# A cross-attention kernel: the U product as six split products on four 32-row tiles

### What is the reference?

```python
h = _layernorm(x, gamma, beta)
Q = (h @ Wq).reshape(B, NQ, N_HEADS, HEAD_DIM)
K = (context @ Wk).reshape(B, NC, N_HEADS, HEAD_DIM)
V = (context @ Wv).reshape(B, NC, N_HEADS, HEAD_DIM)
attn = jnp.einsum('bihd,bjhd->bhij', Q, K)
attn = jax.nn.softmax(attn, axis=-1) * scale
vals = jnp.einsum('bhij,bjhd->bihd', attn, V).reshape(B, NQ, INNER)
out = vals @ Wo + bo
return x + out
```

### What does the change do?

c_u (the keys in blocks of 32 rows) holds two pairs in one buffer and no longer eight in two. ScalarE rounds it into c_hi and GpSimd makes the rest c_lo, every second step. Every step ScalarE rounds the transposed probabilities p_t into p_hi and GpSimd subtracts to make the rest p_lo; the U product waits for p_lo, and is made of hi*hi, lo*hi and hi*lo for both blocks of keys, six rounds of four matmuls with 32 rows each, in float32r. The transposition waits for p_hi and p_lo of the pair before and no longer for the U product. In the first step of each group the first head of G comes behind the second quad of the last product. The scaled queries are written over x_in, and xn is gone.

```diff
+def has_twice(P):
+    return P % 2 == 0 and P < PAIRS
+def g_ahead(P):
+    return P >= B_STEPS and P % GP > 0
...
-        c_u = [sb(f"c_u{i}", [P128, GP, 2, DC]) for i in range(2)]
+        c_u = sb("c_u", [P128, 2, 2, DC])
+        c_hi = [sb(f"c_hi{i}", [P128, 2, 2, DC], F32R) for i in range(2)]
+        c_lo = [sb(f"c_lo{i}", [P128, 2, 2, DC], F32R) for i in range(2)]
...
+        p_hi = sb("p_hi", [P128, 2, HEADS, BLK], F32R)
+        p_lo = sb("p_lo", [P128, 2, HEADS, BLK], F32R)
...
 # GpSimd
+            def keys_low(it, p, group, buf):
+                wait(pool, c_hi_done, it, p, group)
+                nc.gpsimd.tensor_tensor(c_lo[buf][:, :, :, :], c_u[:, :, :, :], c_hi[buf][:, :, :, :].bitcast(F32),
+                                        ALU.subtract).then_inc(c_lo_done, 1)
+            def probs_low(it, p):
+                wait(pool, p_hi_done, it, p, lambda P: u_count(P + 1, 1))
+                nc.gpsimd.tensor_tensor(p_lo[:, :, :, :], p_t[:, :, :, :], p_hi[:, :, :, :].bitcast(F32),
+                                        ALU.subtract).then_inc(p_lo_done, 1)
...
             def step(it, p):
                 like = step_like(it, p)
+                if has_u(like):
+                    probs_low(it, p)
                 norm_here = has_x(like + 1)
...
                 if norm_here:
                     norm_scale()
+                if has_twice(like):
+                    keys_low(it, p, lambda P: P // 2 + 1, p // 2 % 2)
                 if has_u(like):
...
 # ScalarE
+            def keys_high_u(buf):
+                nc.scalar.activation(c_hi[buf][:, :, :, :], c_u[:, :, :, :], ACT.Copy).then_inc(c_hi_done, 1)
+            def probs_high(it, p):
+                wait(act, pt_done, it, p, lambda P: u_count(P + 1, 1))
+                nc.scalar.activation(p_hi[:, :, :, :], p_t[:, :, :, :], ACT.Copy).then_inc(p_hi_done, 1)
...
             def step(it, p):
                 like = step_like(it, p)
+                if has_u(like):
+                    probs_high(it, p)
...
                 u_whole(it, p, 3)
+                if has_twice(like):
+                    wait(act, c_u_in, it, p, lambda P: 128 * (P // 2 + 1))
+                    keys_high_u(p // 2 % 2)
...
 # VectorE, ahead of the transposition
-                    for c in range(CHUNKS):
-                        wait(dve, u_done[c], it, p, lambda P: u_count(P + 1, 1))
+                    wait(dve, p_hi_done, it, p, lambda P: u_count(P + 1, 1))
+                    wait(dve, p_lo_done, it, p, lambda P: u_count(P + 1, 1))
...
 # TensorE
-                for b in range(2):
+                factors = [(b, keys_part, probs) for b in range(2)
+                           for keys_part, probs in ((c_hi, p_hi), (c_lo, p_hi), (c_hi, p_lo))]
+                for n, (b, keys_part, probs) in enumerate(factors):
                     for c in range(CHUNKS):
                         rows = slice(BLK * c, BLK * c + BLK)
-                        last = nc.tensor.matmul(ps_r[0:DC, U_BANK[c], :], c_u[g][rows, t, b, :],
-                                                p_t[rows, b, :, :], start=(b == 0), stop=(b == 1))
+                        last = nc.tensor.matmul(ps_r[0:DC, U_BANK[c], :], keys_part[g][rows, t, b, :],
+                                                probs[rows, b, :, :], start=(n == 0), stop=(n == 5))
...
                 last_quad(it, p, 0)
-                if like >= B_STEPS:
+                if g_ahead(like):
                     g_head(it, p, 0)
                 last_quad(it, p, 1)
...
-                if like < B_STEPS:
+                if not g_ahead(like):
                     g_head(it, p, 0)
```

More of the change, by code:

```diff
@@ L134, in xattn_kernel @@
     c_dram = ctx_768.rearrange("(g b) k d -> g k b d", b=GSEQ)
-    blk_dram = ctx_768.rearrange("(g t two) (b k) d -> g two b k t d", t=GP, two=2, k=BLK)
+    blk_dram = ctx_768.rearrange("(n t two) (b k) d -> n two b k t d", t=2, two=2, k=BLK)
     xd_dram = x.rearrange("(n t two) s d -> n (two s) t d", t=2, two=2)
@@ L162, in xattn_kernel @@
         x_in = sb("x_in", [P128, GP, DQ])
-        xn = sb("xn", [P128, GP, DQ])
         p_sb = [sb(f"p_sb{i}", [P128, HEADS, NK]) for i in range(2)]
         p_t = sb("p_t", [P128, 2, HEADS, BLK])
+        p_hi = sb("p_hi", [P128, 2, HEADS, BLK], F32R)
+        p_lo = sb("p_lo", [P128, 2, HEADS, BLK], F32R)
         x_res = [sb(f"x_res{i}", [P128, 2, DQ]) for i in range(2)]
@@ L207, in xattn_kernel @@
         u_moved = [sem(f"u_moved{i}") for i in range(2)]
-        c_u_in = [sem(f"c_u_in{i}") for i in range(2)]
+        c_u_in, c_hi_done, c_lo_done = sem("c_u_in"), sem("c_hi_done"), sem("c_lo_done")
         o_stored = [sem(f"o_stored{i}") for i in range(2)]
@@ L220, in xattn_kernel @@
         g_done, g_out, fill_done, fill_out = sem("g_done"), sem("g_out"), sem("fill_done"), sem("fill_out")
-        pt_done = sem("pt_done")
+        pt_done, p_hi_done, p_lo_done = sem("pt_done"), sem("p_hi_done"), sem("p_lo_done")
         xt_done, xt_out = sem("xt_done"), sem("xt_out")
@@ L306, in load_keys, with load_u_keys @@
                 sp.dma_start(c_in[:, :, :], c_dram[group]).then_inc(c_in_done, 16)
-            def load_u_keys(group, buf):
+            def load_u_keys(group):
                 for c in range(CHUNKS):
                     for b in range(2):
-                        sp.dma_start(c_u[buf][BLK * c:BLK * c + BLK, :, b, :], blk_dram[group, c // 2, b]
-                                     ).then_inc(c_u_in[buf], 16)
+                        sp.dma_start(c_u[BLK * c:BLK * c + BLK, :, b, :], blk_dram[group, c // 2, b]
+                                     ).then_inc(c_u_in, 16)
             sp.dma_start(wk_sb, Wk).then_inc(wk_in, 16)
@@ L318, in _ @@
             sp.dma_start(wo_sb, Wo.rearrange("(c p) d -> p c d", p=P128)).then_inc(wo_in, 16)
-            sp.wait_ge(xn_done, GP)
+            sp.wait_ge(xt_done, 1)
             sp.dma_start(x_in[:, :, :], x_dram[1]).then_inc(x_in_done, 16)
@@ L322, in _ @@
             load_keys(1)
-            load_u_keys(0, 0)
-            load_u_keys(1, 1)
+            load_u_keys(0)
             def move_b():
@@ L352, in step @@
                     group = number(sp, it, 2, p // GP + 2)
-                    wait(sp, xn_done, it, p, lambda P: GP * (P // GP + 2))
+                    wait(sp, xt_done, it, p, lambda P: P // GP + 2)
                     sp.dma_start(x_in[:, :, :], x_dram[group]).then_inc(x_in_done, 16)
@@ L358, in step @@
                     load_keys(group)
-                if p % GP == 2 and like >= GP and like // GP + 1 < GROUPS:
-                    group = number(sp, it, 2, p // GP + 1)
-                    for c in range(CHUNKS):
-                        wait(sp, u_done[c], it, p, lambda P: u_count(P, 1))
-                    load_u_keys(group, (p // GP + 1) % 2)
                 if has_rows(like + 2):
@@ L373, in step @@
                     sp.dma_start(o_dram[double], x_res[buf][:, :, :]).then_inc(o_stored[buf], 16)
+                if has_twice(like) and like + 2 < PAIRS:
+                    double = number(sp, it, BODY // 2, p // 2 + 1)
+                    wait(sp, c_lo_done, it, p, lambda P: P // 2 + 1)
+                    load_u_keys(double)
             run(sp, step, last=6)
@@ L393, in norm_scale @@
                 for t in range(GP):
-                    nc.gpsimd.tensor_scalar(xn[:, t, :], x_in[:, t, :], meanvar[:, t, 0:1], rstd[:, t:t + 1],
+                    nc.gpsimd.tensor_scalar(x_in[:, t, :], x_in[:, t, :], meanvar[:, t, 0:1], rstd[:, t:t + 1],
                                             ALU.subtract, ALU.mult).then_inc(xn_done, 1)
@@ L509, in step @@
                     second_half(2)
-                g_from_bank(it, p, 0)
+                if g_ahead(like):
+                    g_from_bank(it, p, 0)
                 if has_last(like) and p % 2 == 0:
@@ L586, in _ @@
             for t in range(GP):
-                nc.vector.tensor_scalar(xn[:, t, :], x_in[:, t, :], meanvar[:, t, 0:1], rstd[:, t:t + 1],
+                nc.vector.tensor_scalar(x_in[:, t, :], x_in[:, t, :], meanvar[:, t, 0:1], rstd[:, t:t + 1],
                                         ALU.subtract, ALU.mult).then_inc(xn_done, 1)
@@ L683, in queries @@
                 for t in range(GP):
-                    last = nc.tensor.transpose(ps_t[:, t * P128:(t + 1) * P128], xn[:, t, :], ident[:, :])
+                    last = nc.tensor.transpose(ps_t[:, t * P128:(t + 1) * P128], x_in[:, t, :], ident[:, :])
                 last.then_inc(xt_done, 1)
@@ L808, in u_product @@
                     return
[L809 to L812, removed]
+                g, t, before = (p - 2) // 2 % 2, p % 2, like - 1
+                if p % 2 == 0:
+                    wait(pe, c_lo_done, it, p, lambda P: P // 2)
+                wait(pe, p_lo_done, it, p, lambda P: u_count(P + 1, 1))
                 wait(pe, g_out, it, p, (lambda P: g_count(P) + 1) if has_g(like) else g_count)
@@ L824, in u_product @@
                 pe.sem_inc(u_begun, 1)
```

(10 more changed lines are left out.)

### What did one profiled run look like?

The page is one execution under the profiler, slowest core; times in us unless marked ns, Lnnn a source line. Parts: engine busy times, 40 slices in busy tenths (PEclk is TensorE's granted clock), DMA queues, the critical chain, the costliest instruction groups (busy, mean ns, idle before and its releaser), DMA issues.

```text
span 664.0 us, 12223 instructions
## 1 busy us (share of the span) xinstructions
PE 628.4 (95%) x3900; PEld 393.9 (59%) x3900; DVE 447.4 (67%) x656; ACT 441.5 (66%) x782; POOL 347.3 (52%) x275
## 2 busy tenths in 40 slices
PE   9997999999999999999999999999999999998776
PEld 8753655566566556656655665665566556654456
DVE  4366686777668677766867776686767668666750
ACT  5666776767767676776767677677767766774540
POOL 1236456465555646565464656557464645644540
PEclk9998999999999999999999999999999999998987
DMA  5403232414233242323324232332423233132221
GB/s 139 104 0 79 70 80 71 101 47 100 64 81 80 64 99 49 97 63 87 80 59 99 56 92 61 89 82 54 99 59 94 56 94 83 34 89 64 64 63 48
DMA packets 107686, 49.73 MB, mean 75 GB/s; under 512 B 31824, under 2 KB 107344, under 8 KB 107664
## 3 DMA queue, kind: packets, MB, share of 16 engines
q1 hardware_dynamic: 107088, 48.92, 30.4%
q10 hardware_dynamic: 576, 0.53, 0.3%
HBM read 19.66 MB, written 4.19 MB: 36 GB/s over the span
## 4 chain that ended last, share of the span: by engine, by line
PE 78%; DVE 10%; issue 6%; ACT 3%; POOL 1%; DVEq 0%; DMA 0%; SPq 0%; POOLq 0%
PE ps_r L829 18%; PE ps_s L777 13%; PE ps_r L671 10%; PE ps_r L672 8%; PE ps_r L673 8%; PE ps_o L671 6%; PE ps_o L673 6%; PE ps_o L672 6%; DVE rowmax L644 3%; DVE p_t L614 2%; ACT u_sb L458 2%; DVE ct_lo L563 2%; DVE p_sb L648 1%; DVE u_sb L622 1%; PE ps_r L873 1%
## 5 line engine op out<-in xcount | busy, mean ns | idle before, releaser
L410 POOL TENSOR_TENSOR p_sb<-p_sb,rowinv 128x1024 f32<-128x1024 f32 x64 | 121.6, 1901 | 180.5 <-DVE rowinv L635 180.5
L421 POOL TENSOR_TENSOR u_sb<-u_all,u_sb 96x512 fp32r<-96x512 f32 x128 | 162.1, 1286 | 81.7 <-ACT u_all L466 80.8
L458 ACT ACTIVATE u_sb<-ps_r 96x512 fp32r<-96x512 f32 x256 | 131.2, 594 | 89.1 <-PE ps_r L829 89.1
L622 DVE TENSOR_TENSOR u_sb<-ps_r,u_sb 96x512 fp32r<-96x512 f32 x128 | 82.1, 681 | 123.1 <-ACT u_sb L458 123.1
L450 ACT ACTIVATE g_sb<-ps_r 128x512 f32<-128x512 f32 x240 | 143.1, 602 | 25.5 <-PE ps_r L673 23.1
L829 PE MATMUL ps_r<-p_t,c_u 32*96 32x512 f32 x1024 | 129.2, 618 | 7.7 <-DVE x_res L605 4.8
L777 PE MATMUL ps_s<-g_sb,h_t 128*64 128x512 f32 x512 | 124.2, 606 | 0.4 <-ACT h_t L443 0.4
L671 PE MATMUL ps_o<-u_sb,b_hi 128*128 128x256 f32 (+1 forms) x396 | 117.1, 296 | 2.0 <-DMA u_sb<-u_sb 2.0
L671 PE MATMUL ps_r<-ct_hi,a_hi 96*128 96x512 f32 x240 | 104.0, 433 | 14.1 <-DVE ct_lo L563 14.1
L502 ACT ACTIVATE p_sb<-p_sb 128x1024 f32<-128x1024 f32 x64 | 67.8, 1059 | 71.9 <-DVE p_sb L648 71.9
L672 PE MATMUL ps_o<-u_sb,b_hi 128*128 128x256 f32 (+1 forms) x396 | 113.1, 286 | 0.0
(11 more groups left out here) (75 smaller groups left out, 633.8 us busy)
## 6 DMA issues: line engine op xcount, KB each, us to landing
u_sb<-u_sb SPq DMA_DIRECT2D x192, 128.0 KB, 2.4
c_u<-in_ctx SPq DMA_DIRECT2D x128, 48.0 KB, 2.0
x_in<-in_x SPq DMA_DIRECT2D x16, 256.0 KB, 2.9
x_res<-in_x SPq DMA_DIRECT2D x32, 128.0 KB, 2.2
out_x<-x_res SPq DMA_DIRECT2D x32, 128.0 KB, 2.2
c_in<-in_ctx SPq DMA_DIRECT2D x16, 192.0 KB, 3.4
g_sb<-in_L_xattn_Wq ACTq DMA_DIRECT2D x1, 512.0 KB, 5.1
g_sb<-in_L_xattn_Wo SPq DMA_DIRECT2D x1, 512.0 KB, 9.5
```

The lines of the kernel that those rows point to most:

```text
L410: nc.gpsimd.tensor_tensor(probs[:, :, :], probs[:, :, :], rowinv[:, :].unsqueeze(2).to_broadcast([P128, HEADS, NK]), ALU.mult).then_inc(p_ ...
L421: nc.gpsimd.tensor_tensor(u_chunk(u_lo, p, c), u_all[n][:, :].rearrange("p (h q) -> p h q", q=BLK), u_chunk(u_hi, p, c).bitcast(F32), ALU. ...
L458: nc.scalar.activation(u_chunk(u_hi, p, c), u_bank(c), ACT.Copy).then_inc(u_hi_done, 1)
L622: nc.vector.tensor_tensor(u_chunk(u_lo, p, c), u_bank(c), u_chunk(u_hi, p, c).bitcast(F32), ALU.subtract).then_inc(u_lo_dve, 1)
```

### How fast was the old version?

| what | value |
|---|---|
| time, median of 3 runs | 666.46 us (666.37 to 666.96) |
| the profiled execution's own time / its span | 665.83 us / 664.0 us |
| granted TensorE clock, mean (200 to 600 us) | 0.986 (1.00) |
| TensorE busy | 628.4 us (95%) |
| VectorE busy | 447.4 us (67%) |
| ScalarE busy | 441.5 us (66%) |
| GpSimd busy | 347.3 us (52%) |
| U product, L829 | 1024 records, 129.2 us busy |
| exponential, L502, 128x1024 | mean 1059 ns, x64 |
| u_all, L466, 96x512 | mean about 620 ns, x128 |
| first matmul of G waits for ct_lo | 14.1 us in 15 waits |

### Did it help?

The edit cost 20.8% of the run time.

The changed kernel takes 806.68 us (median of 4 runs, 803.5 to 810.27) against 666.71 us (median of 4); the ratio is 1.2085, 95% interval 1.2016 to 1.2155. It is slower by 140 us, four times what was forecast (33 us), and outside the range.

The account below looks back on a forecast made before the run. The loop through GpSimd was to replace TensorE as pacesetter: 2.6 us lost when scaling x, 0.8 in two others, 1.4 gained in the ct_lo pair; net 2.0 to 2.3, times 15.5, 31 to 36 us. Expected 700 us, between 680 and 728.

Parts of the forecast that it names:

- TensorE's own gain, 2.9 us per four pairs: On TensorE: U product 0.5 us less per pair, plus 0.91 us hidden once in four pairs; alone some 45 us.
- The wait for ct_lo: On TensorE: g_head waits 0.91 us for ct_lo; moving the first g_head behind a quad hides it once in four pairs.
- the 621 of the forecast: Whole-kernel time in us if TensorE's saving of some 45 us came alone, without the loop through GpSimd.
- The loop through GpSimd: U product, ScalarE's copies, two GpSimd subtractions, next p_lo, next U product: about 9.0 us in pairs that do not scale x.
- these pairs at 9.5 to 9.8 us: Pairs not scaling x: rounding p behind ScalarE's other copies lengthens the loop to 9.5 to 9.8 us in two of three.
- The step that scales x: 11.8 us: GpSimd's work in one piece, 11.6 us, 11.8 with hand-overs, against 9.21 before: 2.6 us lost.
- The length of p_lo, 1.90 us, by the multiplication: On GpSimd: p_lo taken as 1.90 us because it has as many elements as the multiplication L410.
- c_lo outside the scaling step: On GpSimd: c_lo estimated at 1.1 us, but counted only in the scaling pair; the other pairs' loop sum has none.
- The way to the other side: GpSimd subtracts contiguous tiles far quicker, p_lo 1.0 us, c_lo 0.6: TensorE's gain shows, about 648 us; faster given 0.1.

### Why the prediction named the right cause and gave a quarter of the loss

The main cause of the 140 us is that the rest of the probabilities, p_lo, is made on GpSimd between one pair's U product and the next. With the product left as it is, but reading the rounded probabilities twice and not waiting for the rest, the changed kernel takes 666.0 us in place of 806.7. With the rest added to the kernel before and nothing else changed but the rounding that it needs, that kernel goes from 666.2 to 759.8 us. The forecast had this cause and put 33 us on it. Three terms were missing or too small: TensorE's lower clock after its waits (36 us come back when it is kept up), the rest of the keys, c_lo, counted at nothing in every second pair without scaling (63 us come back when it is made one step later, a part of them through the clock), and p_lo's own length (2.36 us, not 1.90). The prediction's steps in turn:

**TensorE's own gain, 2.9 us per four pairs.** Half right. The wait for ct_lo, the rest of the transposed keys, went as was said: with the order of G changed alone the kernel takes 654.3 us in place of 666.9. The U product was put at 0.5 us less per pair; from its start to the scores' start it went from 1.90 us (332.72 to 334.62) to 1.56 (308.54 to 310.10), and the unhindered distances between products went from 9.21 to 8.85, so 0.36. The six rounds do follow one another in 0.23 us, as was taken from the split products of G; but the forecast compared them with the 1.97 us to the end of the last record, which the scores before had not waited for, and left out the 0.16 us that pass at the product's ends (1.56 less six times 0.233). With p_lo not made at all and not waited for, the kernel takes 639.6 us, not the 621 of the forecast.

**The loop through GpSimd** (U product, ScalarE's copies, GpSimd's subtractions, p_lo, next U product). Right in that p_lo on GpSimd decides: TensorE waits 121.7 us for it in all, though GpSimd is busy for only 65% of the span. A loop of dependences does not show as a full engine. But what comes last ahead of p_lo differs from pair to pair. In the pair that scales x it is GpSimd's own work, with one gap of 0.45 us. In the pair whose c_lo waits it is the way through ScalarE's copies and the subtractions. In the other two it is the rounding of the probabilities on ScalarE, 56.5 us of waits in all, and it comes late because it stands behind copies that wait for TensorE's scores and the products of G behind them. The prediction named the place behind the other copies and put these pairs at 9.5 to 9.8 us; they took 12.3 and 11.8, and 10.7 and 10.2 with the clock kept up.

**The step that scales x: 11.8 us.** Measured 12.4. The power, the multiplication, four scalings, c_lo, the two subtractions for U's rest and p_lo stand on GpSimd with no gap but one of 0.45 us, as was reckoned: 308.29 to 320.56 us, or 12.3 us, against 11.6. The gap and p_lo's greater length, 0.9 us together, more than make up the difference.

**The length of p_lo, 1.90 us, by the multiplication.** Mis-sized: 2.36 us. The multiplication reads 1024 elements and 16 repeated ones, the subtraction twice 1024; no run separates this from the other operation and output type. The nearer row was the subtraction for U's rest, 1.27 us for 512 elements. Four times 0.46 is 1.8 us per group, an estimated 28 us in all; no run changed the length alone. The Trainium skill, "GPSIMD Engine Reference", section "Elementwise — side-by-side cycle accounting", gives 4497 ns for a GpSimd addition of 2048 float32 elements and puts it down to the second input; half of that is an estimate of 2.25 us for p_lo, and the trace, with 2.36, agrees.

**c_lo outside the scaling step.** Here the prediction failed in its mechanism. c_lo is made twice in four pairs, once in the step that scales x and once outside it, and for the second the prediction counted no time, as though its 1.0 us fitted into GpSimd's wait. But c_lo stands ahead of the subtractions for U's rest in GpSimd's program and waits for c_hi, which ScalarE makes behind both copies of U. ScalarE had the first copy ready at 337.3 us; GpSimd, idle since 334.8, waited for c_hi until 338.32, made c_lo, and came to its subtractions at 339.30, 2.0 us late. That pair took 11.3 us and not 9.5 to 9.8. With c_lo moved into the next step's idle time it took 9.8, and the kernel 743.8 us, 63 us less.

**TensorE's clock.** Not counted at all. Where TensorE had been idle for 3.53 or 2.46 us ahead of the U product, the granted clock in the 3 us after it was 0.69 and 0.60 on average, that is, for part of them 1.2 GHz in place of 2.4; after 0.68 and 1.61 us it was 1.00. From the start of such a U product to the scores 2.29 and 2.03 us passed, not 1.56, and the scores took 2.80 and 3.08 us, not 1.94. Both lie on the way to the next p_lo: ScalarE's copies of U wait for the product, and the rounding of the probabilities stands behind copies of G that TensorE makes after the scores. With unread matmuls put into the wait the clock stayed at 1.00 and the kernel took 770.6 us: 36 us of the loss. The Trainium skill, "TensorE: Matmul & The Clock Gate", section "The HAM clock gate (the "warmup" mystery)", says that the slow level is the default and that activity releases it; by that rule the unread matmuls bring the clock back, and the trace agrees.

Put together for four pairs, as an estimate: 2.0 to 2.3 us were forecast; p_lo's length adds 1.8, the c_lo that waits about 1.5, the clock 3.0 (47.7 less 44.7). That makes 8.3 to 8.6 of the 9.1; the rest of 0.5 to 0.8 us no run assigns. The parts are not independent: moving c_lo also brought back part of the clock, and no run did both.

**The way to the other side** (GpSimd subtracts quickly, and TensorE's gain shows at 648 us) did not occur; p_lo was longer than reckoned, not shorter, and the subtraction of 512 elements in 1.27 us, in the trace of before, already spoke against 1.0 us for 1024. Even without any wait for p_lo on TensorE the kernel only comes to 666.0 us, since the multiplication of the probabilities stands behind p_lo on GpSimd and VectorE's transposition then waits 34.2 us for it in all.

### What carries over to other kernels?

Before work is given to an engine that is half idle, follow its program once round: what must end before the new instruction starts, and who waits for it. Here 2.4 us on an engine that was busy for 52% of the time cost more than any saving on the full one could bring. Look too at what an instruction waits for in the place where it is put: one that waits for a late operand holds up all that stands behind it, and the same instruction one place later can cost nothing. And if the change makes TensorE wait for some microseconds in every round, the work after the wait has to be priced at the lower clock as well.

### What did the runs show of the hardware?

An instruction of VectorE on four elements per partition took as long as the whole of GpSimd's p_lo. The timeline of VectorE in the changed kernel:

```profile
305.80 2.41 DVE L602 TENSOR_SCALAR var_eps<-meanvar 128x4 f32<-128x4 f32 x1
308.13 1.21 DVE L675 TENSOR_REDUCE rowsum<-p_sb 128x16 f32<-128x1024 f32 x1
```

L602, which adds EPS to the variances, took 0.17 us each time before; now its median is 2.41 us in 16 executions. It started 0.02 us after p_lo (305.78) and ended with it. The reduction behind it, which ran beside GpSimd's power, kept its length (1.21 us), as did the transpositions (1.23 us). The Trainium skill, "SBUF — State Buffer", section "Who interferes with whom", says that VectorE and GpSimd share one pair of ports, that it is locked for a whole instruction, and that tensor_scalar is among the operations that can take it while a reduction never does; the trace agrees. It cost little here: the multiplication on GpSimd started 0.45 us after its turn.

How long TensorE waited does not alone tell whether its clock fell. In the kernel with c_lo one step later, one U product had waited 2.47 us, and in the 3 us behind it the granted clock was 0.64; another had waited 2.58 us, and there it was 1.00. In the kernel before with p_lo added it was 0.64 after a wait of 1.80 us and 1.00 after one of 1.88 us.

Four matmuls on four tiles of 32 rows in float32r take one round of 0.23 us for 512 columns, the distance that split products of 96 rows have, so that 24 of them are 1.64 us from the first start to the last end.
